# Attention rows replicated by the load instead of by a matrix product, in a spectral attention kernel

### Which function is being tuned?

```python
q_freq, k_freq, v_freq = (jnp.fft.rfft(t, axis=2) for t in (q, k, v))   # 16 heads of 16 lanes
_, idx = jax.lax.top_k(jnp.abs(q_freq).mean(axis=-1), 64)               # per batch and head
attn = softmax((q_freq[idx].real * k_freq[idx].real).sum(-1) / 4)       # one number per frequency
out_freq = broadcast(q_freq.mean(axis=2))
out_freq = out_freq.at[idx].set(attn * v_freq[idx].real)                # attn is the same for a head's 16 lanes
out = jnp.fft.irfft(out_freq, n=1024, axis=2) @ Wo + bo
```

### What was edited?

The load of the attention rows now reads each head's row sixteen times and writes it to the sixteen partitions of that head, in two transfers per batch, straight into the tile `av`, which now has two buffers. VectorE multiplies `av` in place with the spectrum, both blocks in one instruction. The spread products, their small tile `at` and their semaphore are gone from the loop; the load waits for the projection that read the buffer two batches earlier. `rank` now waits for the settled places of the batch before. The single product that spreads the last frequency (`last_frequency`) stays.

```diff
-        at = [sb(f"at{u}", [H, 512]) for u in range(2)]
-        av = sb("av", [P, KB, 512])
+        av = [sb(f"av{u}", [P, KB, 512]) for u in range(2)]
...
             def load_at(b):
                 if b >= 2:
-                    sp.wait_ge(S["spread_ready"], KB * (b - 1))
-                sp.dma_start(at[b % 2][:, :], attn[b * H:(b + 1) * H, 0:512]).then_inc(at_in[b % 2], 16)
+                    sp.wait_ge(S["y_in_psum"], 4 * (b - 1))
+                for m in range(KB):
+                    rows = attn[b * H + m * H // KB:b * H + (m + 1) * H // KB, 0:512]
+                    sp.dma_start(av[b % 2][:, m, :],
+                                 rows.unsqueeze(1).broadcast_to([H // KB, DH, 512])).then_inc(at_in[b % 2], 16)
...
-            def spread(b, m):
-                if m == 0:
-                    pe.wait_ge(at_in[b % 2], 16 * (b // 2 + 1))
-                    if b >= 3:
-                        pe.wait_ge(S["slot_ready"], b - 2)
-                if KB * b + m > 0:
-                    pe.wait_ge(S["av_ready"], KB * b + m)
-                nc.tensor.matmul(pa[:, :], indt[:, m * P:(m + 1) * P], at[b % 2][:, :], start=True,
-                                 stop=True).then_inc(S["spread_ready"], 1)
...
             def project(b):
-                pe.wait_ge(S["av_ready"], KB * (b + 1))
+                pe.wait_ge(S["av_ready"], b + 1)
...
             def rank(b):
                 pe.wait_ge(S["chosen_ready"], b + 1)
-                pe.wait_ge(S["av_ready"], KB * min(b + 3, B))
+                if b > 0:
+                    pe.wait_ge(S["slot_ready"], b)
...
                 inverse(b, 1)
-                if b + 2 < B:
-                    spread(b + 2, 0)
                 inverse(b, 2)
-                if b + 2 < B:
-                    spread(b + 2, 1)
                 inverse(b, 3)
...
-            def attend(b, m):
-                dve.wait_ge(S["spread_ready"], KB * b + m + 1)
-                if b > 0 and m == 0:
-                    dve.wait_ge(S["y_in_psum"], 4 * b)
-                V.tensor_tensor(av[:, m, :], pa[:, :], vspec[:, m, b * NF:b * NF + 512], ALU.mult).then_inc(S["av_ready"], 1)
+            def attend(b):
+                dve.wait_ge(at_in[b % 2], 32 * (b // 2 + 1))
+                V.tensor_tensor(av[b % 2][:, :, :], av[b % 2][:, :, :], vspec[:, :, b * NF:b * NF + 512],
+                                ALU.mult).then_inc(S["av_ready"], 1)
...
                 residual(b, 1)
                 if b + 2 < B:
-                    attend(b + 2, 0)
+                    attend(b + 2)
                 residual(b, 2)
-                if b + 2 < B:
-                    attend(b + 2, 1)
                 residual(b, 3)
```

More of the change, by code:

```diff
@@ L1382, in synthesis_stage @@
         names = ("mean_ready cind_ready small_in rows_in cinv_in tables_in aug_in cinv_high cinv_ready "
-                 "spread_ready av_ready y_in_psum y_high y_split outT_in_psum outT_ready outT_split z_in_psum z_high z_ready "
+                 "av_ready y_in_psum y_high y_split outT_in_psum outT_ready outT_split z_in_psum z_high z_ready "
                  "kc_in_psum kc_high kc_ready rows_placed p_ready p_used last_spread avn_ready last_in_psum last_high last_ready bo_high bo_ready "
@@ L1509, in project @@
                     for m in range(KB):
-                        ins = nc.tensor.matmul(py[n % 3][:, 0:DS], av[:, m, lo:lo + 255:2], w["Wo"][:, m, :],
+                        ins = nc.tensor.matmul(py[n % 3][:, 0:DS], av[b % 2][:, m, lo:lo + 255:2], w["Wo"][:, m, :],
                                                start=(m == 0), stop=(m == KB - 1))
@@ L1581, in _ @@
             last_frequency()
-            spread(0, 0)
-            spread(0, 1)
             prepare(0)
@@ L1586, in _ @@
             project(0)
-            spread(1, 0)
-            spread(1, 1)
             pe.wait_ge(S["cinv_ready"], 1)
@@ L1800, in _ @@
             V.tensor_tensor(bo_s[1], w["bo"][:, :], bo_s[0], ALU.subtract).then_inc(S["bo_ready"], 1)
-            attend(0, 0)
-            attend(0, 1)
+            attend(0)
             dve.wait_ge(S["last_high"], 1)
@@ L1808, in _ @@
             low_y(0)
-            attend(1, 0)
-            attend(1, 1)
+            attend(1)
             spread_means(1)
```

### What does the profiler show before the change?

One profiled execution on the slowest core, in us unless ns is written; L12 is line 12 of the kernel. 1 busy time (PEld: TensorE's weight loads), 2 busy tenths in 40 slices (PEclk: granted clock), 3 DMA queues, 4 the chain that ended last, 5 costly groups with the idle time before them and its releaser, 6 DMA issues. The chain is left out here.

```text
span 1392.6 us, 18915 instructions
## 1 busy us (share of the span) xinstructions
PE 1144.4 (82%) x5773; PEld 909.8 (65%) x5773; DVE 762.0 (55%) x2642; ACT 400.7 (29%) x856; POOL 551.8 (40%) x556
## 2 busy tenths in 40 slices
PE   6988988889958999999999706699998986399982
PEld 6888867778846767676767403467766675288872
DVE  3445445544456565656564272256465666488761
ACT  2222222222224555555555301121111110122220
POOL 1555424504023535353531000044244346277776
PEclk9977699989979999999999855799798988599996
DMA  8444767878643333333330014336345555476661
GB/s 273 150 166 143 249 199 237 267 236 287 217 148 111 95 101 98 100 98 101 97 101 3 4 49 147 80 104 169 127 124 158 143 159 187 151 225 206 212 200 69
DMA packets 127272, 208.63 MB, mean 150 GB/s; under 512 B 22716, under 2 KB 98395, under 8 KB 126310
## 3 DMA queue, kind: packets, MB, share of 16 engines
q1 hardware_dynamic: 81924, 116.71, 27.9%
q0 software_dynamic: 24960, 70.29, 14.7%
q10 hardware_dynamic: 20290, 20.43, 4.3%
HBM read 106.98 MB, written 100.15 MB: 149 GB/s over the span
## 5 line engine op out<-in xcount | busy, mean ns | idle before, releaser
L1843 POOL DMA_INDIRECT by_expert<-sy_x,slot x128 | 124.6, 973 | 283.0 <-DVE slot L1763 248.3
L990 POOL DMA_INDIRECT sp_x<-expert_rows,home x112 | 112.3, 1003 | 232.8 <-DVE sp_sd L1191 204.8
L889 POOL DMA_INDIRECT by_expert<-ffn_x,slot x128 | 124.9, 976 | 157.5 <-DVE slot L785 123.2
L1894 POOL DMA_INDIRECT out_dram<-ffn_tile x136 | 132.3, 973 | 64.4 <-DVE ffn_tile L1964 36.3
L566 PE MATMUL ffn_psY<-w_expert,ffn_tT 128*128 x576 | 144.4, 395 | 7.2 <-DVE vspec L826 7.2
L1925 PE MATMUL ffn_psY<-w_expert,ffn_tT 128*128 x544 | 132.4, 388 | 10.3 <-ACT ffn_tT L1951 10.2
L1019 PE MATMUL sp_ps<-w_fwd,sp_sd 128*128 128x256 f32 x512 | 114.7, 383 | 16.9 <-DVE sp_sd L1191 16.9
L566 PEld LDWEIGHTS ffn_psY<-w_expert,ffn_tT 128*128 128x128 f32 x576 | 106.9, 196 | 22.7 <-issue 7.6
L1019 PEld LDWEIGHTS sp_ps<-w_fwd,sp_sd 128*128 128x128 f32 x512 | 98.2, 192 | 31.4 <-DVE sp_sd L1191 17.3
L826 DVE SCALAR_TENSOR_TENSOR vspec<-ffn_psY,vspec 128x264 f32<-128x264 f32 x144 | 70.7, 492 | 84.3 <-PE ffn_psY L566 84.3
L1925 PEld LDWEIGHTS ffn_psY<-w_expert,ffn_tT 128*128 128x128 f32 x544 | 100.2, 194 | 23.1 <-issue 11.9
(11 more groups left out here) (301 smaller groups left out, 2376.0 us busy)
## 6 DMA issues: line engine op xcount, KB each, us to landing
vspec<-by_expert SPq DMA_DIRECT2D x144, 136.0 KB, 2.9
expert_rows<-vspec ACTq DMA_DIRECT2D x36, 544.0 KB, 4.2
ffn_tile<-by_expert SPq DMA_DIRECT2D x136, 136.0 KB, 2.7
x<-sp_x SPq DMA_DIRECT2D x32, 544.0 KB, 3.7
sy_x<-x SPq DMA_DIRECT2D x16, 1088.0 KB, 5.7
ffn_x<-L_attn_query_dram SPq DMA_DIRECT2D x32, 512.0 KB, 5.0
sy_kc_stage<-sy_kc_high SPq DMA_DIRECT2D x64, 64.0 KB
by_expert<-c_pad SPq DMA_DIRECT2D x3, 1088.0 KB
```

The lines of the kernel that those rows point to most:

```text
L889: pool.indirect_dma_start(out=by_expert[b // HB], out_offset=bass.IndirectOffsetOnAxis(ap=slot[:, b * R + r:b * R + r + 1], axis=0), in_=x ...
L990: pool.indirect_dma_start(out=x[u][:, r, :], out_offset=None, in_=results[2 * b // B], in_offset=bass.IndirectOffsetOnAxis(ap=home[:, at:a ...
L1843: pool.indirect_dma_start(out=by_expert, out_offset=bass.IndirectOffsetOnAxis(ap=slot[:, b * R + r:b * R + r + 1], axis=0), in_=x[u][:, r, ...
L1894: pool.indirect_dma_start(out=dst, out_offset=bass.IndirectOffsetOnAxis(ap=mine[:, ID:ID + 1].bitcast(I32), axis=0), in_=mine[:, 0:D], in_ ...
```

### What were the times without the change?

| what | before |
| --- | --- |
| median of three runs | 1390.54 us (1389.56 to 1396.09) |
| the profiled execution's own time, and its span | 1394.44 us, 1392.6 us |
| mean granted TensorE clock | 0.892 of full speed |
| TensorE busy in the span | 1144.4 us (82%) |
| VectorE busy | 762.0 us (55%) |
| ScalarE busy | 400.7 us (29%) |
| GpSimd busy | 551.8 us (40%) |
| bytes moved by DMA | 208.63 MB |

### Faster or slower?

The edit saved 0.89% of the run time.

| what | before | after |
| --- | --- | --- |
| median of 19 runs | 1394.32 us (1384.30 to 1399.75) | 1382.13 us (1374.51 to 1388.34) |
| ratio, 95% interval | | 0.9911 (0.9886 to 0.9935) |
| profiled execution: span, mean clock | 1392.6 us, 0.892 | 1385.7 us, 0.885 |
| TensorE busy | 1144.4 us | 1104.1 us |
| VectorE busy | 762.0 us | 754.0 us |

The kernel became 12.2 us faster, about a third of the 33.7 us that the forecast's sum took off. TensorE lost 40.3 us of busy time, more than three times what the time fell by.

What follows compares the result with a forecast made beforehand. The prediction took TensorE to bound the loop over the sixteen batches. Its terms, 50.7 - 11 - 4 - 2 = 33.7 us, came off 1390.5 us to give 1357 us, between 1340 and 1378.

Steps and rivals of the forecast that it cites:

- the forecast's sum: The prediction's terms for the whole kernel: 50.7 - 11 - 4 - 2 = 33.7 us off 1390.5 us.
- Removing the products takes work from TensorE's path: Batch loop: 56 spread instructions leave TensorE's queue, 38.2 us busy, none overlapping other matmuls.
- TensorE bounds the loop: Loop over sixteen batches: TensorE busy 135.9 of 150 us; removal saves up to 50.7 us, 12.5 of it idle.
- 512 KB take 2.7 us: Attention-row load per batch: 512 KB instead of 32 KB, some 2.7 us, against 1088 KB in 5.7 us.
- 11 us of waiting remain: Loop: VectorE waits for rows in most batches while TensorE runs two quarters of the inverse; 11 us off the saving.
- The start gives 4 us back: Start: 1 MB stands before the tables in the queue, costing 4 us of the saving.
- 2 us for denser transfers: Added load traffic: denser transfers cost 2 us of the saving.
- The rival: Loop: wide load lands late behind scatter and x, residuals stop, TensorE's clock falls; about 1400 us; slower given 0.06.

### Why was the prediction right in direction and wrong in size?

The main cause of the small gain: the load that replaced the products is wide, and it stands last in a ring that runs through one in-order queue (scatter, load of x, rows, multiply, projection, a later scatter). With the rows cut to 32 KB a batch in the same place of the queue ("small rows" below) the kernel took 1360.9 us, some 20 us below the changed kernel's 1382.1; that run leaves the attention of most lanes out, so most inputs of its projection are zero. With the same bytes, but rows and small copies issued ahead of the load that waits for the scatter ("the new order"), the changed kernel took 1351.8 us.

Over eight batches with the same work before and after, 22.5 us of products and 6.4 us of waiting for their rows went from TensorE. In their place it waited 12.7 us for the new multiply, whose rows came late, and 14.1 us longer for the projected means (4.0 before, 18.1 after), whose small copies stand in the same queue. So those batches took 155.9 instead of 156.7 us.

Point by point ("loop" is the time from the first batch's settled places to the last one's, "start" what lies ahead of it in the stage):

- Removing the products takes work from TensorE's path: right. Its busy time fell by 40.3 us over the whole execution.
- TensorE bounds the loop, so up to 50.7 us come back (38.2 busy, 12.5 idle): this step failed. It took the busy share of TensorE for the bound and held that nothing else would stop it. With small rows the loop fell by 260.9 - 239.0 = 21.9 us in the old order of the queue, and by 231.5 - 214.8 = 16.7 us where both kernels had the new order. TensorE's idle time grew each time; in the old order the wait for the means alone took 15.6 us in eight batches with small rows. In the new order, with the full rows, its idle time in eight batches is 18.5 us against 6.9 with the products kept, and the longest wait in it is no longer one for the queue but for the projection's split: 6.7 us, against 1.4 with the products kept.
- The products' price was in part the clock's. With its products kept and its queue reordered the kernel before took 1365.9 us; in eight batches TensorE's busy time on the same instructions fell from 142.5 to 127.7 us, at a granted clock of 1.00 instead of 0.89.
- 512 KB take 2.7 us, by the rate at which x was loaded: mis-sized. In the turns where VectorE waited for rows, the multiply began 9.0 to 10.3 us after the issue of the wide rows in the old order, and 5.4 to 5.9 us after that of small ones: some 3.6 us more in a turn. In the loop the wide rows cost 255.9 - 239.0 = 16.9 us.
- 11 us of waiting remain, since TensorE has two quarters of the inverse to run: mis-sized. Between 890 and 1150 us VectorE waited 34.0 us for rows, and TensorE 24.7 us for VectorE, after those quarters had run; and VectorE, stopped at the multiply, has other work of the same chain behind it.
- Not foreseen: the second chain. Small copies stand behind the same load of x; ScalarE may not overwrite the means before they have left. TensorE's wait for it rose from 5.1 to 19.3 us between 890 and 1150 us. With the rows alone moved ahead it rose to 32.0 us, while that edit brought only 12 us, and nothing at all in the kernel before (1391.9 against 1392.3 us).
- The start gives 4 us back: the cost was mis-sized, and a saving left out. The wide rows cost 65.5 - 57.7 = 7.8 us there, by the run with zeros of as many bytes in their place; TensorE waited 7.0 us for a small load behind them, 2.3 us behind the zeros. But without the products the start fell from 71.3 to 57.7 us, so in sum it became 5.8 us shorter. The sum counted the products of fourteen batches and none of the start's.
- 2 us for denser transfers: no run shows this term apart.
- The rival, that late rows stop VectorE and TensorE, was the right mechanism for the first of the two waits, without turning the saving into a loss. The second it did not name, and the clock, which it did name, hardly moved (0.89 to 0.88 over the eight batches). By its own terms, fourteen times 4 us against 50.7 us, it gives some 1396 us rather than 1400.

With small rows the old order gave 1394.3 - 1360.9 = 33.4 us, nearly the 33.7 us of the sum. That is luck: 13.6 us of it came from the start (71.3 to 57.7 us), which the sum had not counted as a saving, and 21.9 us from the loop, less than half of the 50.7 us.

Order and width are not separate terms: the wide rows cost 16.9 us of the loop in the old order and 223.4 - 214.8 = 8.6 us in the new one. In either order the change itself is worth about the same: 12.2 us in the old one, 14.1 us in the new one (1365.9 against 1351.8). How much of the rows' price could be had back by another shape of the transfer stays open; it was not tried. Open as well is whether zeros in the projection have a part in the times of the runs with small rows.

### What carries over to other kernels?

Before work is taken off the busiest engine, follow the ring that hands buffers round, through the queues' program order, and compare its length with the engine's time per batch: the saving ends where the ring begins. In an in-order queue, issue what the next batch needs ahead of a load that waits for a store; here that was worth about 30 us, with or without the change. And move every load and copy of that queue that something waits for, not only the first one that shows a wait: moving the rows alone brought nothing in the kernel before. Price work that is to be removed at the full clock: here the lower clock had made it look dearer.

### What did the runs show of the hardware?

Replicating by transfer was slow for its bytes. At the start of the stage 1 MB of rows, each read sixteen times, and 1 MB of zeros stand in the same place. Two windows of 1.5 us each, first of the changed kernel with its rows, then of the one with zeros (the last two columns are the busy share of the 16 DMA engines and GB/s):

```profile
848.50:850.00 1.50, 1.31 (x4) 0.43 (x4) 0.47 (x2) 0.00 (x0) 0.00 (x0) 0.50 0.40 120
```

```profile
844.50:846.00 1.50, 1.20 (x6) 0.81 (x6) 0.54 (x2) 0.00 (x0) 0.00 (x0) 0.50 0.96 313
```

The rows keep 0.40 of the engines busy and move 120 GB/s, the zeros 0.96 and 313 GB/s. The load of the inverse table behind them landed 10.5 us after its issue, against 7.5 us behind zeros and 5.2 us in the kernel before. The slowest dimension of the rows' source is the 8 heads of a block; that of the zeros is 128 partitions. The Trainium skill, page "DMA: Bandwidth & Descriptors", section "Why a DMA increments its semaphore by 16 and not by 1", says that a transfer is split over the largest number of engines, up to 16, that divides the slowest dimension of both sides; by that the rows would run on 8 engines and the zeros on 16. By it the rows could fill half of the engines at most (an estimate by that page), and the share of 0.40 against 0.96 agrees with that; no run here varied that dimension alone, and the rows also read the same bytes sixteen times.

The clock moved without the work. In the kernel before, TensorE had a granted clock of 0.89 over the eight batches, and of 1.00 with the queue reordered and the same products: there it had 6.9 us of idle time instead of 14.2. Idle time in total does not set it, though: the changed kernel in that order had 18.5 us of it and a clock of 0.96. A spread instruction took 675 ns on average instead of 766 between 890 and 1150 us, so part of the 38.2 us that the prediction put down to the products (33.3 us in the reordered kernel) was the lower clock.

One multiply of 1024 elements with both inputs in SBUF took 1223 ns, less than two of 512 elements with one input in PSUM (2 x 691 ns).
